# Cross-attention in a decoder layer: scores and maxima two sequences ahead, rows of whole sequences in five slots

### What does this kernel compute?

```python
q = (tgt @ Wq.T).reshape(b, t, H, HD).transpose(0, 2, 1, 3)      # H = 16 heads of HD = 16
k = (src @ Wk.T).reshape(b, s, H, HD).transpose(0, 2, 1, 3)
v = (src @ Wv.T).reshape(b, s, H, HD).transpose(0, 2, 1, 3)
scores = jnp.einsum('bhtd,bhsd->bhts', q, k) / np.sqrt(HD)
scores = jnp.where(mask, scores, -jnp.inf)
attn = jax.nn.softmax(scores, axis=-1)
out = jnp.einsum('bhts,bhsd->bhtd', attn, v)
out = out.transpose(0, 2, 1, 3).reshape(b, t, d)
return out @ Wo.T
```

### What was edited?

Query rows, key rows and the mask row of a whole sequence are loaded together, 13 DMAs, into one of five slots. Four sequences are loaded during the projection; the others follow in the attention, each once its slot's last logits are done. Scores and maxima run two sequences ahead of the logits; the transpose of the maxima of b + 1 stands behind the second pair of logits of b. The attention's loops over pairs of sequences are unrolled on every engine.

```diff
-def load_rows(sp, dram, q_pack, b, half, came):
-    some = slice(half * HALF, (half + 1) * HALF)
-    for r, (of_q, _) in enumerate(TERMS):
+def load_rows(sp, dram, q_pack, k_pack, b, came):
+    for r, (of_q, of_k) in enumerate(TERMS):
         rows = slice(r * HD, (r + 1) * HD)
...
+        sp.dma_start(q_pack[rows, :, :], dram["q_parts"][of_q].rearrange("(h d) t -> d h t", d=HD)
+                     [:, :, bass.ds(b * T, T)]).then_inc(came, 16)
+        sp.dma_start(k_pack[rows, :, :], dram["k_parts"][of_k].rearrange("(h d) s -> d h s", d=HD)
+                     [:, :, bass.ds(b * S2, S2)]).then_inc(came, 16)
+    sp.dma_start(k_pack[MASK_ROW:MASK_ROW + 1, :, :], dram["mask_add"][bass.ds(b, 1), :]
+                 .rearrange("b (o s) -> b o s", o=1).to_broadcast([1, H, S2])).then_inc(came, 16)
...
                 for g in range(G):
                     step(g, g % 2)
-                    if g < len(TERMS):
-                        load_keys(sp, dram, k_pack, g, s["keys_in"])
-                    if g == 0:
-                        sp.wait_ge(s["ones"], 3)
-                        load_masks(sp, dram, k_pack, s["keys_in"])
-                        sp.dma_start(k_pack[Q_ROWS:ALL_ROWS, 1:H, :], k_pack[Q_ROWS:ALL_ROWS, 0:1, :]
-                                     .to_broadcast([PARTS, H - 1, B * S2])).then_inc(s["keys_in"], 16)
                     if g == 1:
                         sp.wait_ge(s["out0"], 16 * PARTS)
-                        load_rows(sp, dram, q_pack[0], 0, 0, s["rows_in"])
+                        sp.wait_ge(s["ones"], 2 * SLOTTED)
+                        load_rows(sp, dram, q_pack[0], k_pack[0], 0, s["rows_in"])
                     if g == 2:
-                        load_rows(sp, dram, q_pack[0], 0, 1, s["rows_in"])
+                        load_rows(sp, dram, q_pack[1], k_pack[1], 1, s["rows_in"])
+                    if g == 3:
+                        sp.wait_ge(s["out1"], 16 * PARTS)
+                        load_rows(sp, dram, q_pack[2], k_pack[2], 2, s["rows_in"])
+                    if g == 4:
+                        load_rows(sp, dram, q_pack[3], k_pack[3], 3, s["rows_in"])
...
-                pool.memset(k_pack[MASK_ROW:ALL_ROWS, 0:1, :], 1.0).then_inc(s["ones"], 1)
-                for i in range(2):
+                for i in range(SLOTTED):
+                    pool.memset(k_pack[i][MASK_ROW:ALL_ROWS, :, :], 1.0).then_inc(s["ones"], 1)
...
                 def step(b, i):        # VectorE
-                    ahead = within(b + 1, B)
+                    ahead = within(b + 2, B)
                     for n in range(SCORES):
                         if ahead:
-                            maxima(b + 1, n)
-                        if n == 1 and within(b - 2, B):
-                            residual(b - 2)
+                            maxima(b + 2, n)
+                        if n == 1:
+                            if within(b + 1, B):
+                                rows_of_maxima(b + 1)
+                            if within(b - 2, B):
+                                residual(b - 2)
                         if n == 3 and within(b - 1, B):
                             normalise(b - 1, 1 - i, 1)
                     if ahead:
-                        split(b + 1)
-                        rows_of_maxima(b + 1)
+                        split(b + 2)
                     normalise(b, i, 0)
...
                 def step(b, i):        # TensorE
-                    ahead, behind = within(b + 1, B), within(b - 1, B)
-                    for p in range(6):
-                        logits(b, i, p)
+                    ahead, behind = within(b + 2, B), within(b - 1, B)
+                    for p in range(PAIRS):
                         if ahead:
-                            scores(b + 1, 1 - i, p)
-                        if p == 1 and behind:
-                            weigh(b - 1, 1 - i, 1)
-                    if ahead:
-                        for n in range(6, SCORES):
-                            scores(b + 1, 1 - i, n)
-                    weigh(b, i, 0)
-                    if ahead:
-                        maxima_by_row(b + 1)
-                    for p in range(6, PAIRS):
-                        logits(b, i, p)
+                            scores(b + 2, p)
+                        logits(b, p)
+                        if p == 1:
+                            if within(b + 1, B):
+                                maxima_by_row(b + 1)
+                            if behind:
+                                weigh(b - 1, 1 - i, 1)
+                        if p == 5:
+                            weigh(b, i, 0)
                     if behind:
                         output(b - 1, 1 - i)
...
-            shared["q_pack"] = [m_middle.sb(f"q_pack{i}", [P, H, T], BF16) for i in range(2)]
-            shared["k_pack"] = m_middle.sb("k_pack", [P, H, B * S2], BF16)
+            shared["q_pack"] = [m_middle.sb(f"q_pack{i}", [P, H, T], BF16) for i in range(SLOTTED)]
+            shared["k_pack"] = [m_middle.sb(f"k_pack{i}", [P, H, S2], BF16) for i in range(SLOTTED)]
```

More of the change, by code:

```diff
@@ L899 @@
 X_LEVELS, W_LEVELS = 32767.0, 127.0
-HALF = H // 2
-LOADED = 16 * len(TERMS)
-KEYS_LOADED = 16 * (len(TERMS) + 2)
+LOADED = 16 * (2 * len(TERMS) + 1)
+SLOTTED = 5
+LOADED_BEFORE = 4
 Q_ROWS = MASK_ROW + 1
 ALL_ROWS = Q_ROWS + PARTS
-def load_rows(sp, dram, q_pack, b, half, came):
-    some = slice(half * HALF, (half + 1) * HALF)
-    for r, (of_q, _) in enumerate(TERMS):
+def load_rows(sp, dram, q_pack, k_pack, b, came):
+    for r, (of_q, of_k) in enumerate(TERMS):
         rows = slice(r * HD, (r + 1) * HD)
[L913 to L926, removed]
+        sp.dma_start(q_pack[rows, :, :], dram["q_parts"][of_q].rearrange("(h d) t -> d h t", d=HD)
[4 more added lines that the diff above has]
+                 .rearrange("b (o s) -> b o s", o=1).to_broadcast([1, H, S2])).then_inc(came, 16)
 def diagonal(v_block):
@@ L959, in project_pass @@
         s = {n: m.sem("p_" + n) for n in """w_in raw_in0 raw_in1 xhat transposed x_t0 x_t1 q q1 q_rest q2 q3
-            out0 out1 ones const keys_in ident scaled product ints turned attention_in rows_in""".split()}
+            out0 out1 ones const ident scaled product ints turned attention_in rows_in""".split()}
         with nc.Block() as block:
@@ L978, in _ @@
                     step(g, g % 2)
-                    if g < len(TERMS):
-                        load_keys(sp, dram, k_pack, g, s["keys_in"])
-                    if g == 0:
-                        sp.wait_ge(s["ones"], 3)
-                        load_masks(sp, dram, k_pack, s["keys_in"])
-                        sp.dma_start(k_pack[Q_ROWS:ALL_ROWS, 1:H, :], k_pack[Q_ROWS:ALL_ROWS, 0:1, :]
-                                     .to_broadcast([PARTS, H - 1, B * S2])).then_inc(s["keys_in"], 16)
                     if g == 1:
                         sp.wait_ge(s["out0"], 16 * PARTS)
-                        load_rows(sp, dram, q_pack[0], 0, 0, s["rows_in"])
+                        sp.wait_ge(s["ones"], 2 * SLOTTED)
+                        load_rows(sp, dram, q_pack[0], k_pack[0], 0, s["rows_in"])
                     if g == 2:
-                        load_rows(sp, dram, q_pack[0], 0, 1, s["rows_in"])
+                        load_rows(sp, dram, q_pack[1], k_pack[1], 1, s["rows_in"])
[4 more added lines that the diff above has]
+                        load_rows(sp, dram, q_pack[3], k_pack[3], 3, s["rows_in"])
                 sp.wait_ge(s["out0"], 16 * PARTS * G // 2)
-                sp.wait_ge(s["rows_in"], 2 * LOADED)
-                sp.wait_ge(s["keys_in"], KEYS_LOADED)
+                sp.wait_ge(s["rows_in"], LOADED_BEFORE * LOADED)
                 sp.wait_ge(s["attention_in"], 2 * 16)
@@ L1004, in _ @@
             def _(pool):
-                pool.memset(k_pack[MASK_ROW:ALL_ROWS, 0:1, :], 1.0).then_inc(s["ones"], 1)
-                for i in range(2):
-                    pool.wait_ge(s["ones"], i + 1)
+                for i in range(SLOTTED):
+                    pool.memset(k_pack[i][MASK_ROW:ALL_ROWS, :, :], 1.0).then_inc(s["ones"], 1)
+                    pool.wait_ge(s["ones"], 2 * i + 1)
                     pool.memset(q_pack[i][MASK_ROW:MASK_ROW + 1, :, :], 1.0).then_inc(s["ones"], 1)
-                pool.wait_ge(s["ones"], 3)
+                    pool.wait_ge(s["ones"], 2 * i + 2)
                 pool.memset(ident_b[:], 0.0).then_inc(s["const"], 1)
@@ L1185, in attention_pass @@
         top_bank = ps_top[:].bitcast(BF16)
-        s = {n: m.sem("a_" + n) for n in """in00 in01 in10 in11 top_in v_block
+        s = {n: m.sem("a_" + n) for n in """top_in v_block
             scores top top_split top_tr top_t logits probs sums ln rsum heads wo x""".split()}
+        rows_in = [m.sem(f"a_rows_in{i}") for i in range(SLOTTED)]
         def part_of_top(part):
@@ L1194, in _, with load, maxima_rows, wait_loaded @@
             def _(sp):
[L1195 to L1200, removed]
+                def load(b):
```

(71 more changed lines are left out.)

### What did one profiled run look like?

How to read it: one execution, slowest core, us unless ns; L and a number is a source line. 1 busy time by engine, 2 the same in 40 slices (tenths; PEclk the granted TensorE clock), 3 DMA queues, 4 the chain that set the end, 5 groups by cost and what they waited for, 6 DMA issues and landing times. The chain is left out here.

```text
span 1039.3 us, 16137 instructions
## 1 busy us (share of the span) xinstructions
PE 823.9 (79%) x5200; PEld 616.4 (59%) x5200; DVE 692.6 (67%) x1112; ACT 553.0 (53%) x867; POOL 111.2 (11%) x93
## 2 busy tenths in 40 slices
PE   4638999997399999999865526888888884996698
PEld 3526888885288888888733214455555552442698
DVE  1364999998767677667458234566566655797698
ACT  2447989875364554444364222443344342786894
POOL 1000000000222101222047000000000000330000
PEclk9978999999699999999978765998899897899799
DMA  9430000000200000000099971122112200000012
GB/s 251 143 95 1 1 1 1 1 1 0 91 2 1 0 0 0 0 0 0 1 232 149 160 157 53 53 59 60 50 55 54 57 23 6 0 0 1 21 61 81
DMA packets 56301, 49.89 MB, mean 48 GB/s; under 512 B 5407, under 2 KB 54047, under 8 KB 55900
## 3 DMA queue, kind: packets, MB, share of 16 engines
q1 hardware_dynamic: 56259, 49.36, 20.4%
HBM read 33.37 MB, written 15.40 MB: 47 GB/s over the span
## 5 line engine op out<-in xcount | busy, mean ns | idle before, releaser
L1267 DVE TENSOR_REDUCE a_top<-a_ps_s 128x4 f32<-128x480 f32 x128 | 78.6, 652 | 74.7 <-PE a_ps_s L1343 73.9
L865 PE MATMUL c_ps_h<-c_xk,c_wk 128*128 128x512 f32 x384 | 99.0, 408 | 18.5 <-DVE c_xk L804 9.6
L1249 ACT ACTIVATE a_probs<-a_ps_p 120x512 f32<-120x512 f32 x128 | 71.9, 591 | 63.8 <-PE a_ps_p L1356 62.4
L865 PEld LDWEIGHTS c_ps_h<-c_xk,c_wk 128*128 128x128 f32 x384 | 70.9, 193 | 44.3 <-DVE c_square L830 20.0
L873 PE MATMUL c_ps_o<-c_wv,c_squares 128*128 128x256 f32 x768 | 94.2, 284 | 0.0
L873 PEld LDWEIGHTS c_ps_o<-c_wv,c_squares 128*128 128x128 f32 x768 | 92.7, 192 | 0.1
L1343 PE MATMUL a_ps_s<-k_pack,q_pack 97*128 (+1 forms) x512 | 59.6, 232 | 29.2 <-PEq L962 19.2
L1356 PE MATMUL a_ps_p<-q_pack,k_pack 100*120 100x256 bf16 x256 | 52.7, 300 | 31.8 <-DMA q_pack<-a_top_t 24.4
L1688 PE MATMUL o_ps<-w_out,o_hi 128*128 128x256 f32 x256 | 63.7, 289 | 15.9 <-DVE o_lo L1656 15.8
L757 ACT ACTIVATE c_square<-c_ps_h 128x512 f32<-128x512 f32 x64 | 38.3, 599 | 61.8 <-PE c_ps_h L865 59.0
L1343 PEld LDWEIGHTS a_ps_s<-k_pack,q_pack 97*128 97x128 bf16 x512 | 40.7, 103 | 43.8 <-issue 31.5
(11 more groups left out here) (261 smaller groups left out, 1845.4 us busy)
## 6 DMA issues: line engine op xcount, KB each, us to landing
q_pack<-q_parts SPq DMA_DIRECT2D x192, 64.0 KB, 2.4
q_parts<-p_q_parts SPq DMA_DIRECT2D x24, 256.0 KB, 10.8
k_pack<-k_parts SPq DMA_DIRECT2D x6, 960.0 KB
xs<-in_x SPq DMA_DIRECT2D x4, 1024.0 KB, 13.0
out<-xs SPq DMA_DIRECT2D x16, 256.0 KB, 2.3
k_parts<-s_k_parts SPq DMA_DIRECT2D x6, 480.0 KB, 7.4
s_ctx<-in_ctx SPq DMA_DIRECT2D x2, 960.0 KB, 10.4
context_values<-s_values SPq DMA_DIRECT2D x2, 960.0 KB, 6.2
```

The lines of the kernel that those rows point to most:

```text
L865: last = pe.matmul(ps_h[h % 2][:], w_k[w_part][:, k, h * P:(h + 1) * P], k_parts[x_part][:, k, :], start=(n == 0 and k == 0), stop=(n == l ...
L1249: act.activation(probs[:, p, :], ps_p[p % 2][0:S2, :], ACT.Exp, scale=HD ** -0.5).then_inc(s["probs"], 1)
L1267: dve.tensor_reduce(top[:, tile, quad * 4:quad * 4 + 4], ps_s[n % 2][:, 0:4 * S2].rearrange("p (h s) -> p h s", h=4), AX.X, ALU.max, negat ...
```

### What were the times without the change?

| what | value |
|---|---|
| time, median of 3 runs | 1041.22 us (1037.72 to 1044.01) |
| the profiled execution | 1041.12 us, span 1039.3 us |
| TensorE matmuls busy | 823.9 us (79%) |
| VectorE busy | 692.6 us (67%) |
| ScalarE busy | 553.0 us (53%) |
| GpSimd busy | 111.2 us (11%) |
| DMA, whole span | 56301 packets, 49.89 MB |
| attention: first scores to last logits start | 620.4 to 859.9 us |

### Faster or slower?

The changed kernel took 976.27 us (median of 4 runs, 973.7 to 977.02) against 1042.11 us for the kernel before (4 runs, 1037.72 to 1044.01).

What follows compares the result with a forecast made beforehand. It took TensorE, waiting for maxima rows, to bound the attention and DMA the projection. 1041 - 24 - 12 + 3 = 1008 us, raised to 1011 for VectorE's residual and GpSimd memsets; range 994 to 1034, 8 times in 10.

Steps and rivals of the forecast that it cites:

- the first mechanism: Attention: with scores two sequences ahead, TensorE's waits for the transfer of the maxima rows, 24.4 us, go nearly whole.
- The hidden transfer: Attention: maxima of the next sequence, transposed after this one's second pair, have some 10 us to land; saves 24 us.
- The PE order "keeps its other waits": Attention: TensorE's waits other than that for the maxima rows stay as they were; no term in the sum.
- The clock: Attention: TensorE's granted clock was cited as 0.96 in a middle stretch; no gain or loss was counted for it.
- The written-out loops: Unrolled code: adds instruction stalls, named only within the slower case that ends at 1055 us.
- The projection: DMA-held projection: loads 2.3 MB less, 14 us at 160 GB/s, counted as 12 because new key pieces are 240 bytes.
- The longer front: Before the first logits: a second sequence of scores adds 5 us, against some 2 us less behind; net 3 us.
- Room for the key loads: Attention: the new key loads raise a DMA share of 0.21, where there is room.
- The strongest way to a slower time: DMA time goes by pieces: 9,000 more lengthen the projection some 35 us, unrolled code adds stalls; 1055 us, slower 0.09.

### Why was the prediction wrong?

The prediction said 1011 us (994 to 1034); the kernel took 976. The direction and the first mechanism were right, the size was half of what came. The step that failed is the sum's pricing of the order: it took the new order for one wait less, 24 us, and put at nothing the denser packing of TensorE's matmuls, the written-out loops and the clock.

The main cause of the outcome is the order two sequences ahead. With the five slots, the new loads and the written-out loops kept, but TensorE and VectorE in the order of before, one sequence ahead, the kernel took 1033.2 us instead of 976.3: 57 of the 66 us. The larger part of this is that the transfer of the maxima rows now runs beside a sequence's matmuls: with only this transfer put back to just before its use the kernel took 1015.8 us, and 1013.4 us with the loads also issued ahead of it, 39.5 and 37 us more than the changed kernel. The second cause is the written-out loops: alone, on the kernel before, they gave 1024.8 us against 1041.8, 17 us. These parts depend on each other and are no sum.

What the change gave can be read from the traces instead, over twelve sequences in the middle of the attention, which took 178.9 us before and 127.6 us after. Of these 51 us the wait for the maxima rows is 15 (15.7 against 0.4), the loops' own cost at full clock 12 (14.0 against 13.0 us for each sequence), and the half-clock stretches 11 (14.9 against 14.0 us for each sequence before, none after). The 13 us left are the packing: written out and at full clock a sequence of the old order took 13.0 us with 1.3 us of this wait in it, and one of the new order 10.6. The split is an estimate from these windows.

- **The hidden transfer, counted at 24 us.** As a wait it was sized well: TensorE's wait for these rows went from 24.4 to 1.9 us. But on the new loads late rows cost more than this row of before: with the transfer late and the loads issued ahead of it, TensorE waited 32.4 us, up to 5.0 us behind loads that were still moving, and the granted clock in the middle of the attention was 0.91 instead of 1.00. The early transpose also saves the change from a collision that it brings itself.
- **The PE order "keeps its other waits", counted at nothing.** As a sum of waits it held: TensorE's waits for VectorE and ScalarE in the attention were 15.7 us before and are 15.3. But they were 43 short ones, mostly of 0.2 to 0.5 us, and are 21 now, one of 1.0 us for each sequence in the steady part, and the order isn't neutral. Before, TensorE ended each sequence's scores with two in a row, at VectorE's pace, after a wait for ScalarE. With the same loads, the maxima rows late in both and no half-clock stretch, a sequence took 13.0 us in the old order, 1.3 of them waiting for the rows, and 11.2 us two ahead, 0.6 of them waiting. This is the packing above, some 13 us in the twelve sequences, which the sum held at nothing.
- **The clock, without a term.** The half-clock stretches of the kernel before were seen in its rows (0.96 in the stretch cited) and given no term in the sum; over the twelve sequences they cost some 11 us. Short waits have a part in them: with eleven spare matmuls put into these waits, for each sequence, the kernel with written-out loops went from 1024.8 to 1017.1 us and its granted clock from 0.91 to 0.96 up to 1.00.
- **The written-out loops, named only as a risk.** They were thought to cost instruction stalls, and they gave 17 us. Some 12 to 13 are the loops' own cost, as a full-clock sequence took 14.0 us with the loops and 13.0 without, and some 4 are fewer half-clock stretches. TensorE's time on the weighing, both kinds taken together, fell from 77.9 to 70.2 us and that on the scores from 59.6 to 53.7; a weighing matmul on the values at full clock took 385 ns either way, so its part is the clock.
- **The projection, counted at 12 us.** It gave 5: 101.6 to 96.6 us, with the DMA share still at 1.26 and 170 GB/s. Fewer bytes in smaller pieces were worth less than half of the sum by bytes, and ScalarE still waits 24.0 us for its stores.
- **The longer front, counted at 3 us.** From the first scores to the first logits it went from 10.7 to 14.5 us: 3.8, where 5 were counted for this and 2 taken off at the end.
- **Room for the key loads.** Held: the DMA share rose from 0.21 to 0.83 and 1.18, the median time from issue to landing of a maxima row from 1.9 to 6.0 us, and TensorE waited for none of the loads. The maxima rows have a sequence's matmuls to land in, and that is enough. The DMA engines took more of their time for what they moved: a share of 1.18 for 116 GB/s, where before 0.21 went with 58 GB/s, that is 2.8 times the share for each GB/s. The 240-byte pieces are not the main reason: with the keys kept resident, so that whole sequences of query rows in 512-byte pieces were all that was loaded, the share was 0.57 for 66 GB/s, 2.4 times. What else there is in it wasn't told apart. The Trainium skill ("DMA: Bandwidth & Descriptors", Specifications) names 512 bytes as the least size for the full rate; by that page the new key pieces fall short of it and the query pieces, 512 bytes, do not. The step from 2.4 to 2.8 times agrees with it in direction and is small.
- **The strongest way to a slower time** (1055 us, by pieces in the projection and stalls of written-out code) did not come: the projection got shorter and the written-out code faster.

### What carries over to other kernels?

Price a wait on the busiest engine with what follows it: take the transfer's row, then look at the granted clock of the same stretch and at what else the change puts into that queue. Deepen a pipeline together with the slots that give its loads the same lead; with all keys resident and four slots instead of five the same order lost 42 us, most of it to scores that waited for their rows (23.7 us) and to a longer projection (12.5 us). A reordering is not priced by the wait that it removes: at full clock a sequence took 13.0 us in the old order and 10.6 in the new, and only 1.3 us of the difference was that wait. Written-out steps are a measure of looped ones only where they are written out on the busiest engine. Where the granted clock of a busy engine is below 1.00, look at the short waits just ahead of the slow instructions; a few spare matmuls placed there show in one run whether they cost the clock.

### What did the runs show of the hardware?

- TensorE's clock fell to its lower level (1.2 GHz) after runs of short waits, of about 0.2 to 0.5 us, between small matmuls. Filling them with eleven extra matmuls for each sequence, 1.8 us of busy time, kept it at the higher one (2.4 GHz) from 660 to 820 us. Filling a longer gap elsewhere in the sequence, 1.4 us of waiting for a DMA, did not: the weighing still took 1.93 instead of 1.07 us in every second sequence. The short waits alone don't decide it, as the same ones stand in sequences that kept the full clock (13.0 us, clock 1.00). The changed kernel kept the full clock with one wait of 1.0 us left in each sequence. The Trainium skill ("TensorE: Matmul & The Clock Gate", Part 1) has the lower level as the default state, which activity releases; the filled waits agree with that, 8 us faster for more work.
- With the maxima rows late, a wait of 4.6 us for them went with the lower level as well: the weighing behind it took 1.94 instead of 1.07 us.
- The loops over pairs of sequences cost 17 us against the same instructions written out, though the kernel before had some of its first and last sequences outside them already. Without any half-clock stretch it is 1.0 us for each looped sequence of some 124 matmuls, and it shows as scores matmuls that follow each other more slowly, up to 0.61 instead of 0.38 us for four. Nothing in the rows names a stall for instructions, and which engine's loop it is wasn't told apart.
- A DMA of 8 KB took 1.9 us to land where few other transfers were moving, and 6.0 us among whole-sequence loads (medians over the attention). With the same loads and the rows issued later in the sequence, the median was 1.9 to 2.0 us.
